# GpSimd pre-adds half of the products ahead of PE's transposing sums; the first attention scores come in two halves

### What is the reference?

```python
x = x + tanh(g_xattn[0]) * L0_xattn(ctx, ctx, layernorm(x))       # long convolution, 16 heads of width 8
x = x + tanh(g_ffn[0])   * L0_ffn(layernorm(x))                   # dense + top-8 gated low rank
x = x + tanh(g_xattn[1]) * L1_xattn(layernorm(x), ctx)            # int8 projections, 16 heads of width 16
x = x + tanh(g_ffn[1])   * L1_ffn(layernorm(x))                   # shared expert + 8 experts, top 2

def L0_xattn(k, v, q):                # head h, width index i and j, position l
    kv  = einsum('bhil,bhjl->bijhl', k, v)
    out = causal_conv(kv, ssm_kernel) + kv * D
    return einsum('bijhl,bhil->bjhl', out, q)      # sum over the 8 values of i

def attention(q, k, v):               # the core of L1_xattn
    return softmax(q @ k.T / 4) @ v
```

### What does the change do?

GpSimd adds the upper four products to the lower four (in place) for blocks 2 to 7, in turn with its bias additions, and PE sums four terms instead of eight for those blocks. The last block's transposes move from PSUM bank 3 to bank 5. The scores of attention's first block are computed in two halves (heads in banks 0 and 1, then 2 and 3), at steps 8 and 9 of the feed-forward stage; the first maximum is taken at step 8, the second maximum and the first subtraction at step 10. The semaphores `fold` and `a_s0` are new, and `FOLD0 = 2`.

```diff
@@ -337,6 +340,10 @@
             return eng.tensor_tensor(KV[:, h % RING, :, 32:48].rearrange("p c (i j) -> p c i j", i=4),
                                      k.unsqueeze(3).to_broadcast([P, AB, 4, 4]),
                                      k.unsqueeze(2).to_broadcast([P, AB, 4, 4]), ALU.mult)
+
+        def f_bank(b):
+
+            return 5 if b == NB - 1 else 2 + b % 2
 
         def a_bank(b):
 
...
@@ -429,8 +436,10 @@
                     pool.wait_ge(kev, 2)
                 if b == GT:
                     pool.wait_ge(kev, 2 * NG)
-                if b >= 2:
-                    pool.wait_ge(a_s, b - 1)
+                if b == 2:
+                    pool.wait_ge(a_s0, 2)
+                elif b > 2:
+                    pool.wait_ge(a_s, b - 2)
                 for c in range(2):
                     nc.gpsimd.tensor_tensor(KBD[:, b % 2, c], KT[:, c, b, :].unsqueeze(1).to_broadcast([P, 2, P]),
                                             MASK.unsqueeze(2).to_broadcast([P, 2, P]), ALU.mult).then_inc(kbd, 1)
...
@@ -458,8 +467,20 @@
                                             ALU.mult, ALU.mult).then_inc(e_xb, 1)
 
 
-            for b in range(NB - 2):
+            def fold_sums(b):
+
+                pool.wait_ge(prod, 3 * NH0)
+                pair = PR[:, :, :, :, :].rearrange("p (a b) i h j -> p b a (i h j)", a=NL)[:, b]
+                nc.gpsimd.tensor_tensor(pair[:, :, 0:512], pair[:, :, 0:512], pair[:, :, 512:1024], ALU.add
+                                        ).then_inc(fold, 1)
+
+            fold_sums(FOLD0)
+            bias_values(0)
+            fold_sums(FOLD0 + 1)
+            for b in range(1, NB - 2):
                 bias_values(b)
+                if b + FOLD0 + 1 < NB:
+                    fold_sums(b + FOLD0 + 1)
             pool.wait_ge(prep, PREP)
             pool.wait_ge(isum, NB)
             block_keys(0)
...
@@ -547,7 +568,7 @@
             def f_evac(b):
                 act.wait_ge(f_tr, b + 1)
                 nc.scalar.copy(FZT[:, b % 2, :, :],
-                               PS[:, 2 + b % 2, 0:DM].rearrange("p (k n) -> p k n", k=NL)
+                               PS[:, f_bank(b), 0:DM].rearrange("p (k n) -> p k n", k=NL)
                                ).then_inc(f_zt, 1)
 
             def f_exp(b):
...
@@ -557,7 +578,7 @@
 
             def f_mev(b):
                 act.wait_ge(f_mt, b + 1)
-                nc.scalar.activation(FMT[0:NR, b % 2, :], PS[0:NR, 2 + b % 2, 0:P], ACT.Copy, scale=LORA
+                nc.scalar.activation(FMT[0:NR, b % 2, :], PS[0:NR, f_bank(b), 0:P], ACT.Copy, scale=LORA
                                      ).then_inc(f_me, 1)
 
 
...
@@ -940,7 +961,10 @@
             S4 = PS[:, 0:4, :].rearrange("p g (k m) -> p (g k) m", k=4)
 
             def a_max(b, c):
-                dve.wait_ge(a_s, b + 1)
+                if b == 0:
+                    dve.wait_ge(a_s0, c + 1)
+                else:
+                    dve.wait_ge(a_s, b)
                 V_.tensor_reduce(MX1[:, b % 2, 8 * c:8 * c + 8], S4[:, 8 * c:8 * c + 8, :], AX.X, ALU.max
                                  ).then_inc(a_mx, 1)
 
...
@@ -1018,6 +1042,9 @@
 
             for s in range(NB + 3):
                 new, route, end = s < NB, 2 <= s <= NB + 1, s >= 3
+                if s == NB + 2:
+                    a_max(0, 1)
+                    a_subtract(0, 0)
                 if route:
                     f_route(s - 2, 0)
                 if new:
...
@@ -1047,6 +1074,8 @@
                     a_quant(s - 5, 1)
                 if route:
                     f_route(s - 2, 7)
+                if s == NB:
+                    a_max(0, 0)
                 if 4 <= s <= 7:
                     a_stats(s - 4, 0)
                 if 5 <= s <= 7:
...
@@ -1059,9 +1088,10 @@
 
             for s in range(NB):
                 norm, new, moe = s >= 2, s + 3 < NB, s >= 4
-                a_max(s, 0)
-                a_max(s, 1)
-                a_subtract(s, 0)
+                if s >= 1:
+                    a_max(s, 0)
+                    a_max(s, 1)
+                    a_subtract(s, 0)
                 a_subtract(s, 1)
                 if new and s >= 1:
                     a_stats(s + 3, 0)
...
@@ -1258,18 +1288,24 @@
                     pe.wait_ge(prod, 3 * NH0)
                 if b >= 2:
                     pe.wait_ge(x1, b - 1)
+                terms = 8
+                if b >= FOLD0:
+                    pe.wait_ge(fold, b - FOLD0 + 1)
+                    terms = 4
                 for a in range(NL):
-                    for i in range(8):
-                        ins = M(PS[:, b % 2, P * a:P * a + P], PR[:, NB * a + b, i].rearrange("p h j -> p (h j)"), I, start=(i == 0), stop=(i == 7),
-                                is_transpose=True)
+                    for i in range(terms):
+                        ins = M(PS[:, b % 2, P * a:P * a + P], PR[:, NB * a + b, i].rearrange("p h j -> p (h j)"), I,
+                                start=(i == 0), stop=(i == terms - 1), is_transpose=True)
                 ins.then_inc(isum, 1)
 
             def f_transpose(b):
                 pe.wait_ge(f_z, b + 1)
                 if b >= 2:
                     pe.wait_ge(f_me, b - 1)
+                if b == NB - 1:
+                    pe.wait_ge(vev, NB)
                 for k in range(NL):
-                    ins = TR(PS[:, 2 + b % 2, P * k:P * k + P], FZ[:, b % 2, P * k:P * k + P], I)
+                    ins = TR(PS[:, f_bank(b), P * k:P * k + P], FZ[:, b % 2, P * k:P * k + P], I)
                 ins.then_inc(f_tr, 1)
 
             def f_dense(b):
...
@@ -1288,7 +1324,7 @@
 
             def f_mid_t(b):
                 pe.wait_ge(f_rt, FRT * (b + 1))
-                TR(PS[0:NR, 2 + b % 2, 0:P], FMG[:, b % 2, :], I).then_inc(f_mt, 1)
+                TR(PS[0:NR, f_bank(b), 0:P], FMG[:, b % 2, :], I).then_inc(f_mt, 1)
 
             def f_lora(b):
                 pe.wait_ge(f_me, b + 1)
...
@@ -1335,15 +1371,25 @@
                     ins = TR(PS[:, a_bank(b), P * c:P * c + P], Q0[:, b % 2, P * c:P * c + P], I)
                 ins.then_inc(a_qt, 1)
 
+            def first_scores(half):
+
+                pe.wait_ge(a_q, 2)
+                pe.wait_ge(kbd, 2)
+                pe.wait_ge(x1, NB)
+                if half == 1:
+                    pe.wait_ge(f_me, NB - 1)
+                for c in range(2):
+                    for r in (2 * half, 2 * half + 1):
+                        rows = slice(VW * r, VW * r + VW)
+                        ins = M(PS[:, r, 2 * P * c:2 * P * c + 2 * P], AQH[rows, 0, c, :],
+                                KBD[rows, 0, c].rearrange("p s m -> p (s m)"), start=True, stop=True)
+                ins.then_inc(a_s0, 1)
+
             def a_scores(b):
 
                 pe.wait_ge(a_q, 2 * (b + 1))
                 pe.wait_ge(kbd, 2 * (b + 1))
-                if b >= 1:
-                    pe.wait_ge(a_sub, 2 * b)
-                else:
-                    pe.wait_ge(x1, NB)
-                    pe.wait_ge(f_me, NB)
+                pe.wait_ge(a_sub, 2 * b)
                 for c in range(2):
                     for r in range(4):
                         rows = slice(VW * r, VW * r + VW)
...
@@ -1354,7 +1400,7 @@
             def a_turn(b, k):
                 pe.wait_ge(a_sub, 2 * b + k // 2 + 1)
                 if b == 0:
-                    pe.wait_ge((a_q, vev)[k % 2], (4, NB)[k % 2])
+                    pe.wait_ge((a_q, f_me)[k % 2], (4, NB)[k % 2])
                 if 4 * b + k >= 2:
                     pe.wait_ge(a_ex, 4 * b + k - 1)
                 for h in range(4):
...
@@ -1437,9 +1483,10 @@
                     turn_sums(s + 1)
                 if 6 <= s <= 7:
                     a_project(s - 6)
+                if NB <= s <= NB + 1:
+                    first_scores(s - NB)
                 if 2 <= s <= NB + 1:
                     f_mid_t(s - 2)
-            a_scores(0)
 
             def m_transpose(b):
                 pe.wait_ge(m_z, b + 1)
```

More of the change, by code:

```diff
@@ L222, in build @@
         conv = sem("conv")
+        fold = sem("fold")
         prod = sem("prod")
@@ L267, in build @@
             "a_q"))
+        a_s0 = sem("a_s0")
         a_s, a_mx, a_sub, a_et, a_ex, a_pv = (sem(n) for n in (
@@ L310, in build @@
         PREP = 15
+        FOLD0 = 2
         FRT = 8
```

### Where does the old version spend its time?

The page is one execution under the profiler, slowest core; times in us unless marked ns, Lnnn a source line. Parts: engine busy times, 40 slices in busy tenths (PEclk is TensorE's granted clock), DMA queues, the critical chain, the costliest instruction groups (busy, mean ns, idle before and its releaser), DMA issues.

```text
span 230.2 us, 3876 instructions
## 1 busy us (share of the span) xinstructions
PE 189.1 (82%) x1332; PEld 125.3 (54%) x1332; DVE 169.7 (74%) x465; ACT 104.8 (46%) x257; POOL 73.7 (32%) x124
## 2 busy tenths in 40 slices
PE   0379999989999999657697778788788789799991
PEld 0246555575766767323465545566465367356760
DVE  0689999962345788965889999999847835575674
ACT  2440361113242445622267757875575744643540
POOL 1475754031111113633320213422110635463720
PEclk9999999999999999995589999999799979999999
DMA  6989760000000000000000000000000000001002
GB/s 197 380 219 369 283 241 0 3 0 0 3 1 0 0 1 0 3 0 0 0 4 0 1 3 3 0 0 4 0 3 0 1 3 0 0 3 64 27 3 91
DMA packets 5730, 11.00 MB, mean 48 GB/s; under 512 B 752, under 2 KB 4432, under 8 KB 5200
## 3 DMA queue, kind: packets, MB, share of 16 engines
q1 hardware_dynamic: 5072, 9.74, 12.3%
q10 hardware_dynamic: 640, 1.02, 1.2%
HBM read 9.68 MB, written 1.07 MB: 47 GB/s over the span
## 4 chain that ended last, share of the span: by engine, by line
PE 56%; DVE 24%; issue 9%; ACT 6%; DMA 4%; SPq 0%; DVEq 0%; ACTq 0%
PE PS L1526 8%; PE PS L1263 6%; DVE R L953 5%; PE PS L1203 5%; DVE SM L944 5%; PE PS L1205 5%; PE PS L1204 5%; PE PS L1285 4%; DMA X<-x 4%; PE PS L1541 4%; PE PS L1234 3%; PE PS L1508 3%; PE PS L1225 3%; PE PS L1295 2%; PE PS L1350 2%
## 5 line engine op out<-in xcount | busy, mean ns | idle before, releaser
L457 POOL TENSOR_SCALAR T_R<-QT,SM 128x256 bf16<-128x256 f32 x48 | 22.4, 485 | 30.3 <-DVE SM L1016 17.8
L1361 PE MATMUL PS<-CON,R 128*128 128x128 f32 x128 | 19.9, 289 | 1.2 <-ACT R L590 1.2
L944 DVE TENSOR_REDUCE SM<-PS 128x8 f32<-128x1024 f32 x16 | 18.7, 1214 | 2.3 <-PE PS L1350 2.3
L1158 DVE TENSOR_TENSOR R<-R,PS 128x512 bf16<-128x512 f32 (+1 forms) x18 | 12.3, 686 | 10.8 <-ACT R L706 7.0
L706 ACT ACTIVATE R<-PS 128x512 f32<-128x512 f32 x18 | 10.7, 596 | 19.8 <-PE PS L1526 19.7
L590 ACT ACTIVATE R<-PS 128x512 f32<-128x512 f32 x32 | 18.3, 593 | 2.1 <-PE PS L1361 2.1
L435 POOL TENSOR_TENSOR R<-R,CON 128x256 f32<-128x256 f32 x16 | 9.5, 618 | 29.4 <-PE PS L1350 21.8
L953 DVE TENSOR_TENSOR R<-PS,SM 128x1024 f32<-128x1024 f32 x16 | 18.8, 1214 | 0.0
L330 POOL TENSOR_TENSOR R<-CT 128x512 f32<-128x512 f32 x12 | 13.8, 1148 | 12.5 <-PE PS L1205 7.0
L1526 PE MATMUL PS<-T_R,R 128*128 128x512 bf16 x64 | 17.1, 387 | 0.6 <-DVE T_R L1109 0.6
L1361 PEld LDWEIGHTS PS<-CON,R 128*128 128x128 f32 x128 | 15.5, 150 | 3.6 <-issue 3.2
(11 more groups left out here) (146 smaller groups left out, 419.3 us busy)
## 6 DMA issues: line engine op xcount, KB each, us to landing
WST<-w SPq DMA_DIRECT2D x3, 1024.0 KB, 11.3
T_R<-lagged SPq DMA_DIRECT2D x2, 768.0 KB, 7.7
X<-x SPq DMA_DIRECT2D x2, 512.0 KB, 6.8
CT<-ctxr SPq DMA_DIRECT2D x1, 1024.0 KB, 7.6
y<-X SPq DMA_DIRECT2D x8, 128.0 KB, 1.8
WKV<-wkv SPq DMA_DIRECT2D x1, 512.0 KB, 9.8
WQP<-wqp ACTq DMA_DIRECT2D x1, 512.0 KB, 6.4
R<-sw SPq DMA_DIRECT2D x3, 128.0 KB, 4.2
```

The source lines that it names most:

```text
L457: nc.gpsimd.tensor_scalar(XB[:, u % 2, j, :], MX[:, b, :], GG[:, b, e:e + 1], 1.0, ALU.mult, ALU.mult).then_inc(e_xb, 1)
L944: V_.tensor_reduce(MX1[:, b % 2, 8 * c:8 * c + 8], S4[:, 8 * c:8 * c + 8, :], AX.X, ALU.max).then_inc(a_mx, 1)
L1361: ins = TR(PS[:, 4 + k % 2, P * h:P * h + P], SS[:, b % 2, 4 * k + h, :], I)
```

### What were the times without the change?

| | |
|---|---|
| time, median of 3 (lowest, highest) | 231.85 us (231.55, 232.08) |
| the profiled execution: its time, its span | 232.02 us, 230.2 us |
| busy share of the span: PE, VectorE, ScalarE, GpSimd | 82%, 74%, 46%, 32% |
| 72 to 78 us, busy: PE, VectorE, ScalarE, GpSimd | 5.98, 4.12, 1.87, 0.73 us |
| 78 to 84 us | 5.94, 4.22, 2.30, 0.73 us |
| 84 to 90 us | 5.98, 5.50, 2.57, 0.00 us |
| 90 to 96 us | 4.63, 5.36, 3.94, 3.91 us |
| 96 to 100 us | 3.18, 3.38, 2.18, 3.97 us |
| 100 to 104 us | 1.82, 2.18, 0.66, 0.00 us |
| granted PE clock, share of full speed: up to 100 us, 100 to 104, 104 to 116, 116 to 122 | 1.00, 0.87, 0.50, 0.95 |

### Faster or slower?

The edit saved 2.7% of the run time.

The changed kernel took 226.07 us (median of 4; 223.34 to 226.38), the kernel before 231.76 us on the same chip (231.55 to 232.08). The medians lie 5.7 us apart. The ratio is 0.9729, 95% interval 0.9682 to 0.9776, which would be 6.3 us of the time before. The forecast was 228.0 us, 3.85 us less. Ratios and intervals leave out an execution that lies over 1.5% above the fastest of its kernel, so they can differ from the medians beside them.

A forecast was written before the change was run, and what follows sets the result against it. The prediction took PE as bound in the first blocks and VectorE in the last: 231.85 - 1.2 (shorter sums) - 2.6 (stage's end) = 228.0 us, range 225.9 to 230.6.

The forecast's parts named there:

- forecast 1.2: Shorter PE sums: of the 3.8 us gained up to the sixth block, 1.2 us was taken as the gain in time.
- PE is the bound in the first blocks: From 72 to 84 us PE is busy 11.9 of 12 us, so shorter transposing sums shorten these blocks.
- the 0.94 us: Transposing sums: eight fewer at 118 ns each take 0.94 us from a block, 5.7 us over six blocks.
- how GpSimd takes time from VectorE: Blocks with additions: each can hold VectorE up to 2.3 us, largely hidden for four blocks where VectorE waits 1.3 us.
- only what is gained up to the sixth block can move the end: Last blocks, from 84 us: VectorE, busy 5.5 of 6 us, is the bound, so only 3.8 of 5.7 us can count.
- the forecast had 3.8: Gain up to the sixth block from four blocks with shorter sums, 3.8 us before allowing for GpSimd's additions.
- the stage's end: After the last routing: first scores and one maximum, about 3.2 us together, move ahead of it; gain taken as 2.6 us.
- the delayed routing: Stage's end: the maximum moved ahead delays the last routing by about 1.2 us, part of which VectorE would have idled.

### Why the forecast of 228.0 us was too cautious

**The cause.** The kernel became faster by two things that the change took off the path that sets the end: four of the eight terms that PE sums for six blocks (2.5 us, in place of a forecast 1.2); and the first attention scores, one maximum and VectorE's wait during the last routing's way through PE and ScalarE (3.2 us, in place of 2.6, of which 0.2 to 0.7 was given back). A third term, 1.3 us of a stretch at half clock some 60 us later, was forecast at nothing; it is in the traces compared here and not surely the change's. With GpSimd's additions and the shorter sums alone the kernel took 229.18 us, with the scores in halves alone 228.29 us, with both 226.07 and 225.78 us, against 231.76 to 231.88 us before.

**Right: PE is the bound in the first blocks, and a shorter sum shortens them.** The fifth and the sixth block went from 6.01 us each to 5.45 us. With GpSimd's additions left out they took 5.14 us, 0.87 us less than before, near the 0.94 us that the forecast took for eight matmuls fewer.

**Right: how GpSimd takes time from VectorE.** The forecast priced an addition at 2.3 us and it took 2.35. It said that VectorE's tensor_scalar is held until GpSimd's instruction ends; one of 0.18 us took 1.70 us. It said that the hold falls where VectorE waits for PE anyway: with the additions made but eight terms still summed, the way from first to last x1 stayed at 39.3 us. With four terms and no additions at all it was 35.1 us, against 36.75 us with them. So the additions take 1.6 us of the 4.2 us that shorter sums can give, by holding the next x1: 1.6 us in the third and fourth block together and 0.3 us in each of the next two, of which the seventh block gives 0.6 us back. The held tensor_scalar ended at 78.10, 0.03 us behind the addition. This agrees with what the Trainium skill says in "SBUF — State Buffer", section "SBUF: two separate sides": VectorE and GpSimd share one port pair as an exclusive lock, which the first to start holds for its whole instruction. A reciprocal of one column (0.15 us) and an operation with a PSUM input (0.28 us) were not held by a bias addition that ran beside them.

**Wrong: "only what is gained up to the sixth block can move the end".** Up to the sixth block's x1 1.2 us was gained, as forecast: it started 28.4 us after the first before, 27.2 us after. But the seventh and the eighth block gave as much again, 0.6 and 0.7 us, and this is why the folds brought 2.5 us and not 1.2. The step took VectorE as the bound there because it was busy 5.5 of 6 us. PE was busy 5.98 of the same 6. In the last round before, VectorE waited 0.28 us for PE's low-rank product (line 907) and 0.19 us for PE's sums (the last x1 shown above); after, it waited for neither (line 928 is the same operation), and the round shrank from 5.30 to 4.61 us:

```profile
86.31 0.48 DVE L907 SCALAR_TENSOR_TENSOR X<-PS,TG,X 128x256 f32<-128x256 f32 x1 [0.28 <-PE PS L1295]
```

```profile
84.08 0.45 DVE L928 SCALAR_TENSOR_TENSOR X<-PS,TG,X 128x256 f32<-128x256 f32 x1
```

The step was not wholly wrong. With the shorter sums and no additions, 3.5 us were gained up to the sixth block's x1 (the forecast had 3.8), nothing in the seventh block (5.57 us, as before) and 0.7 us in the eighth (4.62 us). So the seventh block's 0.6 us in the changed kernel gives back part of what the additions had cost ahead of it. In the eighth, two engines that were both nearly full bounded the stretch together: what PE gave up was not lost, as far as VectorE had waited for it.

**Mis-sized: the stage's end, 2.6 us forecast, 3.2 us measured.** The forecast took the scores and a maximum off, 3.2 us together, and charged 0.6 us for the delayed routing. Both terms were too small. From the last operation of the last routing to the end of the second subtraction it was 8.9 us before (102.11 to 111.03) and 4.1 us after (101.16 to 105.23), 4.85 us less in place of 3.2. Behind the routing the kernel before had VectorE idle for 2.0 and 1.6 us while PE transposed, ScalarE evacuated and PE multiplied, and then did the scores; this wait went with the rest, and the forecast had counted only the work. The price was 1.6 us, not 0.6: from the last x1 to that operation it went from 12.0 to 13.6 us, because VectorE waited 1.2 us for the scores at step 8 and then took 1.2 us for the maximum, in a place where it had idled only 0.4 us. The whole way from the last x1 to the end of the second subtraction was 17.7 us with the scores in halves alone, 17.6 with the whole change, and 20.7 us with GpSimd's additions and the shorter sums alone, against 20.9 before.

**Not forecast: 0.2 to 0.7 us given back.** From the first block's second subtraction to the second block's first maximum it was 3.0 and 2.5 us in two traces of the changed kernel, and 2.3 us before. VectorE waited 1.47 and 0.95 us there for the second block's scores, 0.74 us before. PE computes them behind the last low-rank product and the work on another block that follows it, and the loss goes with the clock of that stretch: the low-rank product took 1.22 us where the granted clock was 0.50 ahead of it, 0.83 us where it fell to 0.61 during it, and with the scores in halves alone, where the clock fell behind it, 0.70 us, and nothing was lost:

```profile
104.14 0.70 PE L1316 MATMUL PS<-BT,T_R 64*128 64x256 f32 x2 [0.36 <-ACT T_R L569]
```

**Not forecast: the clock.** Before, PE's granted clock was 0.57 of full speed (so mostly at 1.2 GHz, not 2.4) from 164 to 168 us. After, the same work ran at full clock. The windows of before and then of after (busy us of PE, weight load, VectorE, ScalarE, GpSimd, then the granted clock, DMA share and GB/s):

```profile
164.00:168.00 4.00, 3.88 (x42) 2.68 (x43) 1.90 (x8) 1.43 (x3) 1.45 (x2) 0.57 0.02 4
```

```profile
159.00:163.00 4.00, 3.75 (x53) 2.72 (x54) 2.10 (x8) 2.65 (x7) 1.46 (x2) 1.00 0.00 0
```

The same steps of the chain of waits, before and after:

```profile
164.12 0.90 PE PS L1377 x16
165.02 0.54 PE PS L1407 x2
```

```profile
159.05 0.64 PE PS L1423 x16
159.69 0.32 PE PS L1453 x2
```

The way from the last subtraction to the first turned expert rows was 20.7, 20.6 and 20.7 us in the traces where the clock fell between 161 and 172 us (before, additions and shorter sums alone, four terms with no additions) and 19.4 us in each of the four where it did not (the whole change twice, the halves alone, the additions with eight terms). So the 1.3 us goes with the clock's fall. PE had been busy 4.31 of the 6 us ahead of the fall, and 4.24 of 6 us at the same place after, so the traces do not show why it fell in one and not in the other. It is no sure gain of the change: three executions of the kernel before came at a mean clock of 0.976 too, with 229.3 us; against those the changed kernel's executions at 0.974 or 0.975 beside them, 225.0 us, are 4.3 us faster.

### What carries over to other kernels?

Where two engines are both nearly full, look for the small waits that each has for the other before calling one of them the bound: work taken from one comes back as far as the other waited. When work is moved ahead of a dependent chain, the gain is the work plus the idle time that it fills behind the chain, and the price is what it and its own wait add in front; read both from the timeline. Here a stretch at half clock came and went between executions and between kernels, far from any edit, and brought a scatter of a percent; where that is so, compare places in the trace as well as times.

### What did the runs show of the hardware?

A GpSimd addition of 128x1024 fp32 took 2355 ns, twice the 1106 to 1154 ns that a product of 512 took in the mean of each trace, and held a VectorE tensor_scalar of 32 columns until its end: 1.70 us in place of 0.18. It also goes the other way: the bias addition at 80.37 us, started while VectorE's tensor_scalar of 80.20 ran, took 0.83 us in place of 0.73. One execution of the kernel with the additions alone took 969.57 us, with PE busy 942.5 us of it and a granted clock of 1.00; the fifteen others took 227.13 to 230.69 us. Only PE was slow in it: its transposing sums kept it busy 55.3 us in place of 9.9, one matmul of them 1047 ns in place of 273, while VectorE was busy 170.6 us, against 173.6 in an ordinary execution. So a granted clock of 1.00 did not mean full speed there. No trace here shows its cause.
